# One reciprocal root for the whole mixer, and a reordered and fused front of layer 0

**Profiler page.** How to read it: one execution, slowest core, us unless ns; L and a number is a source line. 1 busy time by engine, 2 the same in 40 slices (tenths; PEclk the granted TensorE clock), 3 DMA queues, 4 the chain that set the end, 5 groups by cost and what they waited for, 6 DMA issues and landing times. The chain is left out here.

```text
span 1243.6 us, 17686 instructions
## 1 busy us (share of the span) xinstructions
PE 1008.6 (81%) x5184; PEld 789.3 (63%) x5185; DVE 808.7 (65%) x1852; ACT 545.3 (44%) x775; POOL 528.4 (42%) x497
## 2 busy tenths in 40 slices
PE   2788988979898897989557778778646999999996
PEld 2556766758676675767323344444436899999996
DVE  3547686776867787675458888889642354555554
ACT  2444544453544445344146455554214344444441
POOL 2152717263352626245027758889830222222222
PEclk9888998998879898999668888888668899999998
DMA  6100000000000000000080000000025611111110
GB/s 230 23 1 14 1 15 1 7 9 0 14 0 14 1 11 3 4 10 1 0 276 0 1 0 18 17 17 18 35 68 197 227 33 40 34 34 40 33 34 5
DMA packets 31012, 46.16 MB, mean 37 GB/s; under 512 B 4653, under 2 KB 24750, under 8 KB 30704
## 3 DMA queue, kind: packets, MB, share of 16 engines
q1 hardware_dynamic: 21360, 31.47, 8.6%
q0 software_dynamic: 3408, 8.43, 1.8%
q10 hardware_dynamic: 6192, 5.68, 1.8%
HBM read 34.38 MB, written 11.05 MB: 37 GB/s over the span
## 5 line engine op out<-in xcount | busy, mean ns | idle before, releaser
L933 PE MATMUL l_bank<-l_split 128*128 128x512 f32 (+1 forms) x624 | 149.8, 384 | 9.7 <-DVE l_split L789 7.0
L2063 PE MATMUL moe_hidden<-l_buffers,xres 128*128 128x128 f32 x1248 | 149.9, 280 | 0.7 <-ACT xres L1994 0.7
L2063 PEld LDWEIGHTS moe_hidden<-l_buffers,xres 128*128 128x128 f32 x1248 | 146.6, 196 | 1.2 <-ACT xres L1994 1.0
L2072 PE MATMUL moe_out<-l_buffers 128*128 x624 | 141.0, 379 | 0.0
L933 PEld LDWEIGHTS l_bank<-l_split 128*128 128x128 f32 x624 | 111.0, 207 | 39.4 <-issue 16.2
L2072 PEld LDWEIGHTS moe_out<-l_buffers 128*128 128x128 f32 x624 | 115.6, 190 | 14.2
L742 DVE SCALAR_TENSOR_TENSOR l_buffers<-l_bank,l_buffers 128x511 f32<-128x511 f32 (+2 forms) x120 | 89.1, 748 | 34.9 <-ACT l_buffers L577 32.1
L1762 PE MATMUL l_bank<-l_buffers 128*128 128x512 f32 x192 | 102.2, 683 | 11.5 <-issue 6.2
L2000 ACT ACTIVATE l_buffers<-l_buffers 128x1024 f32<-128x1024 f32 x39 | 41.2, 1057 | 160.4 <-DVE l_buffers L2018 160.4
L1964 POOL TENSOR_TENSOR l_buffers<-l_buffers 128x1 f32<-128x1 f32 x39 | 22.2, 569 | 188.3 <-DVE l_buffers L2034 188.3
L1046 PE MATMUL l_bank<-l_buffers 128*128 128x256 f32 x256 | 77.4, 455 | 19.7 <-ACT l_buffers L624 14.9
(11 more groups left out here) (263 smaller groups left out, 2186.4 us busy)
## 6 DMA issues: line engine op xcount, KB each, us to landing
l_buffers<-in_w SPq DMA_DIRECT2D x16, 1024.0 KB, 6.4
l_buffers<-slots ACTq DMA_DIRECT2D x39, 129.0 KB, 2.2
xres<-in_x SPq DMA_DIRECT2D x1, 3584.0 KB, 17.8
l_buffers<-in_w_in SPq DMA_DIRECT2D x1, 1160.0 KB, 8.2
l_buffers<-in_tables SPq DMA_DIRECT2D x1, 1032.0 KB, 7.1
l_buffers<-l_buffers SPq DMA_DIRECT2D x8, 128.0 KB, 2.2
l_split<-l_own_hi SPq DMA_DIRECT2D x8, 128.0 KB
l_split<-l_own_lo SPq DMA_DIRECT2D x8, 128.0 KB
```

Of the source, the lines that this page charges most:

```text
L933: ins = mm(ps, a, b, start=(i == 0), stop=(i + 1 == len(pairs)))
L2063: ins = mm(hidden_t[s.par][:, f * P:(f + 1) * P], w1_now[:, s.par, k * FF + f * P:k * FF + (f + 1) * P], x_t[:, s.par, k], start=(k == 0), ...
L2072: ins = mm(outs[s.par][:, 0:D], h_t[:, s.par, f], weights[:, bass.ds(e * EXPERT_COLS + (KD * FF + f * D), D)], start=(f == 0), stop=(f == ...
```

**Starting point.**

| what | value |
| --- | --- |
| median of 3 runs | 1243.55 us (1239.12 to 1244.67) |
| profiled execution, its own time / its span | 1245.42 us / 1243.6 us |
| busy in the span: TensorE, VectorE, ScalarE, GpSimd | 81%, 65%, 44%, 42% |
| layer 0, 70 to 560 us (490 us): TensorE, VectorE, ScalarE, GpSimd busy | 427.68, 351.84, 230.80, 206.51 us, granted clock 0.90 |
| end of layer 0, 600 to 630 us: TensorE busy | 14.40 us, granted clock 0.56 |
| mixer, 700 to 860 us (160 us): TensorE, VectorE, ScalarE, GpSimd busy | 125.10, 144.24, 87.42, 125.05 us, granted clock 0.87 |
| mixer: ScalarE waited for GpSimd's power (L1341) | 29.3 us, 6 times |
| GpSimd's power of one column (L1964) / of four (L1341, the one in the rows below) | 0.57 us / 1.01 us |

**Task.**

```python
# layer 0, mixer
zxbcdt = layernorm(x) @ in_proj_w.T            # z 512, xBC 640, dt 8 columns
xBC = silu(causal_conv4(xBC) + conv_b)         # xs 512, B 64, C 64
dt = softplus(dt + dt_bias)
A_cum = cumsum(dt * A)                         # in chunks
Y_diag = einsum('bcln,bcsn,bhcls,bcshp->bclhp', Cq, Bq, Lmat, X)
states = einsum('bcln,bhcl,bclhp->bchpn', Bq, decay_states, X)
yg = rmsnorm(y * silu(z)); x1 = layernorm(x + yg @ out_proj_w.T)
# layer 0, experts
gate_logits = xs @ Wg                          # 8 columns
topw, sel = top_k(gate_logits, 2)
h = einsum('td,edr->ter', xs, A)               # 8 experts x 16 columns
out = einsum('ter,erd->td', h * cw, B)
# layer 1, mixer
xn = x * rsqrt(mean(x * x) + 1e-6)
xc = silu(causal_conv4(xn) + conv_b)
dt, v, gate = split(xc @ in_proj_w)            # then rotation and a chunked scan
```

**Modification.**

- Mixer: the power -0.5 of the mean squares is taken once for all 32 tiles of tokens, ahead of the loop, and the scale of ScalarE's copy is read from that result.
- Layer 0, dt: the product that gives dt is taken from the fp32 rows and weights (loaded a second time as `w_dt`) rather than from the split halves, and the six products of the first convolution block are issued between those of dt.
- Layer 0, front: the pair products (`cb`) and the transposes of B are issued ahead of the decays, and the two uses of the front's banks trade places.
- Layer 0, experts: the 8 gate columns are appended to the 128 expert columns; the product is taken in two halves of two tiles each, ScalarE copies the result to SBUF, and the parts behind it come one or two steps later in the turn.

```diff
-    w_a = cut.take(KD, ER)
-    w_g = cut.take(KD, E0)
+    w_ag = cut.take(KD, ER + E0)
+    w_dt = cut.take(KD, HEADS)
...
-    hw = cut.take(TILES, ER)
+    hg = cut.take(TILES, ER + E0)
+    hw, logits = hg[:, :, 0:ER], hg[:, :, ER:]
...
-    front = banks("front", bank[0:2], [f"xn{k}" for k in range(KD)] + ["dt"] + [f"conv{m}" for m in conv_order] + ["decays", "cb"])
+    front = banks("front", bank[0:2], [f"xn{k}" for k in range(KD)] + ["dt"] + [f"conv{m}" for m in conv_order] + ["cb", "decays"])
...
-    exp = banks("experts", bank[5:6], ["x1_0", "x1_1", "gates", "h", "hw", "ffn0", "ffn1"])
+    exp = banks("experts", bank[5:6], ["x1_0", "hg0", "x1_1", "hg1", "hw", "ffn0", "ffn1"])
...
+            def projected_out(n):
+                ps = exp.read(act, s, f"hg{n}")
+                exp.drain(nc.scalar.copy(hg[:, 2 * n:2 * n + 2].rearrange("p j c -> p (j c)"), ps[:, 0:2 * (ER + E0)]), f"hg{n}")
...
-                ps = exp.read(dve, s, "h")
-                exp.drain(nc.vector.tensor_tensor(
-                    hw.rearrange("p j (e r) -> p (j e) r", r=RANK), ps[:].rearrange("p (je r) -> p je r", r=RANK),
-                    spread(gate[:, 6].rearrange("p j e -> p (j e)"), 2, RANK), ALU.mult), "h")
+                by_expert = hw.rearrange("p j (e r) -> p j e r", r=RANK)
+                nc.vector.tensor_tensor(by_expert, by_expert, spread(gate[:, 6], 3, RANK), ALU.mult).then_inc(hw_ready.sem, 1)
...
             def dt_in():
-                pe.wait_ge(xn_split.sem, xn_split.upto(s))
+                for k in range(KD):
+                    front.taken(pe, s, f"xn{k}")
                 ps = front.open(pe, s, "dt")
...
                 for j in range(TILES):
...
+                    for k in range(KD):
+                        ins = mm(ps[:, j * HEADS:(j + 1) * HEADS], xn_t[:, k, j * P:(j + 1) * P], w_dt[:, k],
+                                 start=(k == 0), stop=(k == KD - 1))
+                    if j + 1 == TILES:
+                        front.fill(ins, "dt")
+                    if j == 0:
+                        pe.wait_ge(xn_split.sem, xn_split.upto(s))
+                    else:
+                        for i in range(2 * j - 2, 2 * j):
+                            ins = mm(conv[:], *pairs[i], start=(i == 0), stop=(i + 1 == len(pairs)))
+                front.fill(ins, f"conv{conv_order[0]}")
...
-                    "3b": lambda: conv_in(4), "4a": decays_in, "4b": pairs_in, "4c": first_chunk}
+                    "3b": lambda: conv_in(4), "4a": pairs_in, "4b": decays_in, "4c": first_chunk}
...
-            return {"0b": lambda: x1_in(0), "1a": lambda: x1_in(1), "1b": lambda: project("gates", w_g, E0),
-                    "2a": lambda: project("h", w_a, ER), "2b": hidden_in, "3a": lambda: output(0), "3b": lambda: output(1)}
+            return {"0b": lambda: x1_in(0), "1a": lambda: project(0), "1b": lambda: x1_in(1), "2a": lambda: project(1),
+                    "3a": hidden_in, "3b": lambda: output(0), "4a": lambda: output(1)}
...
-        def front_stage(s):
-            def norm():
-                if first(s, 0):
-                    pool.wait_ge(ms_made, 4)
-                at = s.index * TILES
-                given = ms[:, at:at + TILES] if isinstance(at, int) else ms[:, bass.ds(at, TILES)]
-                nc.gpsimd.tensor_tensor(rstd[:, s.par], given, minus_half, ALU.pow).then_inc(rstd_ready.sem, 1)
...
+        pool.wait_ge(ms_made, 4)
+        nc.gpsimd.tensor_tensor(inv, ms, minus_half, ALU.pow).then_inc(rstd_ready, 1)
...
             def normed():
-                act.wait_ge(rstd_ready.sem, rstd_ready.upto(s))
+                if first(s, 0):
+                    act.wait_ge(rstd_ready, 1)
                 for j in range(TILES):
-                    ins = nc.scalar.activation(xr[:, j], token_rows(s, j)[:, 0], ACT.Copy, scale=rstd[:, s.par, j:j + 1])
+                    at = s.index * TILES + j
+                    scale = inv[:, at:at + 1] if isinstance(at, int) else inv[:, bass.ds(at, 1)]
+                    ins = nc.scalar.activation(xr[:, j], token_rows(s, j)[:, 0], ACT.Copy, scale=scale)
```

More of the change, by code:

```diff
@@ L55 @@
 NO_TOKEN = float(SEQS * SEQ * 16)
-L0_COLS, L0_SPLIT_COLS, L1_COLS = 29824, 13600, 43200
+L0_COLS, L0_SPLIT_COLS, L1_COLS = 29872, 13600, 43200
 LN_EPS = 1e-5
@@ L364, in layer0 @@
     var1_ready, rstd1_ready, x1_ready = count("var1_ready", 1), count("rstd1_ready", 1), count("x1_ready", 1)
-    top_ready, top_exp = count("top_ready", 1), count("top_exp", 1)
+    top_ready, top_exp, hw_ready = count("top_ready", 1), count("top_exp", 1), count("hw_ready", 1)
     var2_ready, rstd2_ready, x2_ready = count("var2_ready", 1), count("rstd2_ready", 1), count("x2_ready", 1, 1)
@@ L400, in _ @@
         sp.dma_start(w_in, dram["w_in"].rearrange("(k p) n -> p k n", p=P)).then_inc(ready, 16)
-        sp.dma_start(w_a, dram["w_a"].rearrange("(k p) n -> p k n", p=P)).then_inc(ready, 16)
-        sp.dma_start(w_g, dram["w_g"].rearrange("(k p) n -> p k n", p=P)).then_inc(ready, 16)
+        sp.dma_start(w_ag, dram["w_ag"].rearrange("(k p) n -> p k n", p=P)).then_inc(ready, 16)
+        sp.dma_start(w_dt, dram["w_in"].rearrange("(k p) n -> p k n", p=P)[:, :, INNER + CONV:]).then_inc(ready, 16)
         sp.dma_start(w_b, dram["w_b"]).then_inc(ready, 16)
@@ L528, in norm @@
                 rsqrt(rstd2, var2, rstd2_ready)
-            return {"4a": norm}
+            return {"4b": norm}
         slots(pool, front_stage, ssd_stage, experts_stage)
@@ L601, in run_out, with last_silu @@
                 nc.scalar.copy(run[0:RUN_LO + HEADS].rearrange("p j l -> p (j l)"), seg_rows[0:RUN_LO + HEADS]).then_inc(run_ready.sem, 1)
+            def last_silu():
+                silu(4)
+                ps = front.read(act, s, "cb")
+                front.drain(nc.scalar.copy(gm.rearrange("p j l -> p (j l)"), ps[:]), "cb")
             def decays_out():
-                silu(4)
                 ps = front.read(act, s, "decays")
@@ L608, in decays_out @@
                             "decays")
-                ps = front.read(act, s, "cb")
-                front.drain(nc.scalar.copy(gm.rearrange("p j l -> p (j l)"), ps[:]), "cb")
             def first_chunk():
@@ L618, in front_stage @@
             return {"1a": norm_out, "1b": lambda: first_tap(0), "2a": dt_exp, "2b": lambda: silus(0, 2, 2),
-                    "3a": run_out, "3b": lambda: silus(2, 4, 4), "4a": decays_out, "4c": first_chunk}
+                    "3a": run_out, "3b": lambda: silus(2, 4, 4), "4a": last_silu, "4b": decays_out, "4c": first_chunk}
         def ssd_stage(s):
@@ L669, in hidden_out @@
                 exp.drain(nc.scalar.copy(hw_t.rearrange("p j l -> p (j l)"), ps[:]), "hw")
-            return {"0b": lambda: x1_out(0), "1a": lambda: x1_out(1), "2a": second_best, "2b": hidden_out}
+            def projected_out(n):
+                ps = exp.read(act, s, f"hg{n}")
+                exp.drain(nc.scalar.copy(hg[:, 2 * n:2 * n + 2].rearrange("p j c -> p (j c)"), ps[:, 0:2 * (ER + E0)]), f"hg{n}")
+            return {"0b": lambda: x1_out(0), "1a": lambda: projected_out(0), "1b": lambda: x1_out(1),
+                    "2a": lambda: projected_out(1), "2b": second_best, "3a": hidden_out}
         slots(act, front_stage, ssd_stage, experts_stage)
@@ L808, in front_stage @@
             return {"start": norm, "0b": normed, "1a": split, "1b": dt_in, "2a": lambda: other_taps(1), "2b": dt_out, "3a": run_rest,
-                    "3b": lambda: other_taps(4), "4a": state_weights, "4c": first_multiply}
+                    "3b": lambda: other_taps(4), "4b": state_weights, "4c": first_multiply}
         def ssd_stage(s):
@@ L878, in best_two @@
                 exp_chain.begin(s)
[L879 to L883, removed]
+                exp.taken(dve, s, "hg1")
+                best(logits, g1[:, 0], gate[:, 1], gate[:, 2])
+                link(nc.vector.scalar_tensor_tensor(out=gate[:, 3], in0=gate[:, 1], scalar=-3.0e38, in1=logits,
                                                     op0=ALU.mult, op1=ALU.add))
@@ L915, in norm @@
                 normalise(lambda j: token_rows(s, j), lambda j: v[:, j], mv2, rstd2).then_inc(x2_ready.sem, 1)
-            return {"0a": normed, "1b": best_two, "2a": weighted, "3a": lambda: residual(0), "3b": lambda: residual(1),
-                    "4a": variance, "4b": norm}
+            return {"0a": normed, "2a": best_two, "2b": weighted, "3b": lambda: residual(0), "4a": lambda: residual(1),
+                    "4b": variance, "4c": norm}
         slots(dve, front_stage, ssd_stage, experts_stage)
@@ L973, in norm_in, with conv_pairs @@
                     pe.wait_ge(w_split, 4)
+            def conv_pairs(m):
+                c = slice(INNER + m * P, INNER + (m + 1) * P)
+                return [(a, b) for k in range(KD)
+                        for a, b in ((w_hi[:, k, c], xn_hi[:, s.par, k]), (w_hi[:, k, c], xn_lo[:, s.par, k]),
+                                     (w_lo[:, k, c], xn_hi[:, s.par, k]))]
```

(48 more changed lines are left out.)

**Forecast.** TensorE was taken to bound layer 0, with VectorE closest to full in the mixer. Gains of 35 us in layer 0 (5 us by seven steps) and 5 us in the mixer gave 1204 us, between 1182 and 1228.

**After the run.** New time over old: 1.0128, so slower.

The changed kernel takes 1262.31 us (median of 10 runs, 1257.20 to 1270.38) against 1247.47 us before (10 runs, 1239.12 to 1255.89). The ratio is 1.0128, 95% interval 1.0095 to 1.0162: slower by 1.3%, where 1204 us was predicted. The profiled executions span 1255.4 and 1243.6 us.

The account below looks back on a forecast made before the run.

Parts of the forecast that it names:

- Layer 0 is bound by TensorE's work: Layer 0: TensorE bounds the kernel, busy 427.68 of 490 us, so savings were summed on that engine.
- The terms of the gain: Layer 0, TensorE: savings from dt, gate columns, clock and pair products sum to 6 to 8 us a sequence.
- dt from fp32: Layer 0, dt product: at most 4.5 us should become 1.95 us as eight fp32 products, removing about 2 us a sequence.
- the gate columns: Layer 0, experts: a run of 16 narrow records goes, 3.42 us as measured, about 1.95 us at the higher clock.
- pair products ahead of decays: Layer 0, front: a bank free earlier; TensorE's 1.37 us wait for the last convolution tap should mostly go.
- the clock: Layer 0, stretch behind the dt products: part returns from 1.2 to 2.4 GHz, gaining 1 to 2 us.
- The fused product adds a handoff to ScalarE: Layer 0, experts' one bank: because of it about two thirds kept, 5 us by seven full steps, 35 us.
- The strongest way to the other side: Layer 0 paced by handoffs; two more 0.8 us drains each step and the 4 us start give 1255 us; slower 0.03.
- the waits of ScalarE and GpSimd shorten: Mixer: waits of 2.51 and 4.35 us shorten; VectorE's load caps the gain near 2 us a sequence, 14 us.
- the single power at the start: Ahead of the mixer's loop: one power of 32 columns costs about 4 us more at the start.
- the halving: Mixer: net gain of 8 to 10 us, half of it held doubtful, counted as 5 us.

**Why the prediction was wrong.**

The main cause of the measured outcome: the experts' parts of layer 0 were put later in the turn, and that made TensorE wait in the middle of the turn and run more of it at the lower clock. With the experts' part alone put back as it was, the kernel took 1205.2 us instead of 1262.3: front and mixer gave 42 us against the kernel before (1247.5), and the experts' part took 57 back. With the experts' products kept separate and only the positions moved, it took 1293.8 us. So the move costs, and the fused form gives part of it back. Within the move it is mostly the choice of the best two experts, their weights and the hidden transposes: moving them (with the output products and residuals that must follow) raised the time from 1205.2 to 1273.6 us; moving only the output products, residuals, variance and norm gave 1217.0 us, which is not clear of the noise.

How the move costs is seen in the changed kernel's timeline. VectorE's choice is 2.6 us of short dependent operations. Once it is done, ScalarE reaches the exponential of the gates 9 us after its input is ready, where in the turn read it took 0.03 us with the experts' part put back. TensorE then waits 3.08 us for the weighted rows, and waits for nothing there with the experts' part put back. This wait, 15.3 or 15.4 us over five turns, is in every kernel with the late choice and weights and in none without. The choice also stands ahead of VectorE's product of the carried part, for which TensorE waits 1.98 us; but the kernel before waited as long at the same output product, 2.04 us for ScalarE, and was followed by the lower clock too. So that wait takes back a gain of the reordered front (1.12 us at the longest with the experts' part put back); it is no new loss. Behind both waits the granted clock is at 1.2 GHz for a while: the sixteen y products that take 2.00 us elsewhere in the turn took 3.67 us behind the wait for the weighted rows. Over the five turns of the loop (one sequence each) in which experts run, the time without a matmul rose from 52.3 us (336.70 less 284.40, experts' part put back) to 69.6 us (378.80 less 309.17, changed), and busy time from 284.4 to 309.2 us although 80 records fewer were issued. The slower matmuls thus carry more of the loss than the added waits. "TensorE: Matmul & The Clock Gate" in the Trainium skill describes, under "A second HAM failure mode: psum-queue depth-cycling", a bf16 kernel in which small idles between groups of matmuls make the clock swing between its two levels, at a cost in throughput. This fp32 kernel's traces agree: the mean clock over these turns was 0.97 with the experts' part put back and 0.88 in the changed kernel.

Point by point:

- Layer 0 is bound by TensorE's work, so work taken off it is time gained. This is the step that failed. TensorE was busy 427.68 of 490 us before, but its busy time is not a fixed amount: it changes with the granted clock. The change issued 120 records fewer in five turns than the kernel before (1,481 against 1,601), and TensorE was busy 2 us longer (309.17 against 307.12 us).
- The terms of the gain: dt from fp32 removes about 2 us, the gate columns at least 2 us, pair products ahead of decays 1.4 us, the clock 1 to 2 us. The front's part came: with the front alone the kernel took 1219.4 us, 30 us less than before, and was 3.1 us shorter in each of seven turns on average. The mean clock over the five turns with experts rose from 0.90 to 0.95 and 0.97 in the two kernels that have this layer 0. The gate columns were overrated by the row chosen: their 3.42 us stood in two turns of five, and took 1.85, 1.85 and 2.16 us in the others. The fused product is shorter by 1.6 us a turn, 2.2 us for both halves at full clock against 3.8 us for the separate ones with the experts' part put back (1.85 and 1.95 us).
- The fused product adds a handoff to ScalarE through the experts' one bank, so two thirds are kept, 5 us a turn. This is the wrong term: it priced the new copies and put the change of order at nothing. The turns with experts became 4.9 us longer on average (354.3 to 378.8 us for five), not 5 us shorter. Nothing in the sum stood for an exponential at the end of a step of ScalarE, or for the weighted rows that TensorE then waits for.
- The strongest way to the other side: pace by the handoffs between engines, two more drains exposed at 0.8 us each, 1255 us. It has the side and nearly the time, but not the mechanism, so its nearness is luck. The two new copies took 0.39 us each. With no extra copy and only the positions moved the kernel was slower still, 1293.8 us, and the longest new wait is for VectorE's weighted rows, not for a copy. That handoffs pace the loop is right; the ones named were not those.
- Mixer: the waits of ScalarE and GpSimd shorten, 14 us, less 4 us for the single power at the start, halved to 5 us for doubt. The gain came, and the halving was not needed. GpSimd's wait for the exponential fell from 28.0 to 14.4 us. TensorE's wait for the first transposes of the mixer grew from 10.33 to 14.76 us, 4.4 us, as the power of 32 columns took 5.4 us. Net, the mixer on top of the front was worth 11.1 us by the profiled spans; the run times of the two kernels do not separate it from the noise.

Not settled: how the loss divides between the late choice and the late weighted rows, since no run moved one without the other; the waits point at the weighted rows, but a wait does not tell what the clock behind it costs. Nor was it tried why the fused form recovers 31 to 44 us of the 89 to 96 us that the later steps cost with separate products; 1.6 us a turn of shorter work is seen, about 13 us over eight sequences, and the rest is not taken apart. Nor was the clock varied by itself: that it follows the waits is read from the traces, its weight from equal numbers of records at two mean clocks (1,561 records busy for 284.4 us at 0.97 and for 331.3 us at 0.84, nothing late against everything late).

**What to carry to other kernels.**

In a pipeline where the order of work on each engine is fixed, moving a stage "one step later" is a change of its own, to be priced by what the stage now stands in front of and behind. Before it is moved, list for each engine which parts precede and follow it and which engine waits for its result; here an exponential of 0.21 us that had started as soon as its input was there came 9 us late, behind other work in ScalarE's queue, and TensorE waited 3.1 us for what depended on it. And where TensorE looks bound, check its granted clock by stretches: saved matmuls are lost again if the new order brings waits of 2 to 3 us in the middle of a turn.

**What the runs showed of the hardware that was not expected.**

- A wait of only 1.98 us was followed by a stretch of 3.4 us at a granted clock of 0.53. The eight output products in it took 3.55 us, where the kernel before and the changed one take 1.99 and 2.00 us elsewhere; so that short wait cost about 1.6 us more than itself. The kernel before shows the same: behind a wait of 2.04 us the eight took 3.78 us. Behind a wait of 1.11 us, with the experts' part put back, the clock stayed at 1.00.
- The stretch at the lower clock is not a fixed price of a wait. Behind a wait of 4.55 or 4.56 us at the start of a turn the clock was at 0.50 for 3.1 us where only the end of the turn was late (so in three of four turns), and for 12.5 us where the choice and weights were late as well (12.3 to 12.5 us in each of four). So two delays can cost more together than alone: the late end of the turn cost 3 to 15 us by itself and about 20 us on top of the late choice and weights.
- VectorE's four row normalisations (L717) took 1.38 us at 350.66 us of the changed kernel's trace and 4.49 us at 354.29 us, where GpSimd ran four products back to back. "SBUF — State Buffer" in the Trainium skill, under "Who interferes with whom", says that such a VectorE operation and one of GpSimd can block each other on a shared pair of ports; the two durations agree with it. TensorE's wait at the start of each turn, 4.1 us at the longest before and 4.6 after, is for this operation.
